# Projections of a cross-attention layer: keys of all batches in one run of tiles, query tiles between key tiles, the second head group's keys loaded within the stage

## The diff under test

The context comes in as one matrix of 6404 rows in the order text of batches 0 and 1, image of all four batches, text of batches 2 and 3, and is cut into 51 tiles of one kind each (21 of text, 9 of image of which the last has 4 rows, 21 of text). Each has one group for keys and one for values, so there are 16 + 2 x 51 = 118 groups. Step i of one loop does query tile i (while there are any) and key tile i-1. Only the first row tile of the input is loaded ahead of the query weight, and weights of text come before those of the image. A weight's raw copy lies where its low part is then written. The score tiles for the maxima go between the groups, three in a step from step 27 on, and the maxima of head group 0 are done two steps ahead of the end. Queries and keys of head group 1 are loaded from step 31 on, to addresses that the image weights have left. Loads of keys and values are cut in more pieces, to follow the new order in DRAM. Each engine's waits on the end of the stage move to one helper, which ScalarE and VectorE call in the attention's step 2.

The diff, cut to its core (buffers of the attention get their addresses ahead of those of the stage; the loops of ScalarE and GpSimd follow the same order of steps):

```diff
+NCOL = NB * NK
+NU = 51
...
-    KHd = nc.dram_tensor("KHd", (NB, D, NKP), F32).ap()
-    KLd = nc.dram_tensor("KLd", (NB, D, NKP), F32).ap()
-    Vd = nc.dram_tensor("Vd", (NB, NK, D), F32).ap()
+    KHd = nc.dram_tensor("KHd", (D, NCOL), F32).ap()
+    KLd = nc.dram_tensor("KLd", (D, NCOL), F32).ap()
+    Vd = nc.dram_tensor("Vd", (NCOL, D), F32).ap()
...
+    TEXT_AT = (0, NTXT, 2 * NTXT + NB * NIMG, 3 * NTXT + NB * NIMG)
+    IMAGE_AT = [2 * NTXT + NIMG * b for b in range(NB)]
+
+    def tile_at(u):
+        return 128 * u if u < 30 else 128 * u - 124
+
+    def tile_rows(u):
+        return 4 if u == 29 else 128
+
+    def of_image(u):
+        return 21 <= u < 30
...
+    NIT = NU + 2
+    MM, TR = [], [("x", 0)]
+    for i in range(NIT):
+        MM += [("q", i)] if i < NT else []
+        MM += [("k", i - 1), ("v", i - 1)] if 0 <= i - 1 < NU else []
+        TR += [("x", i + 1)] if i + 1 < NT else []
+        TR += [("q", i - 1)] if 0 <= i - 1 < NT else []
+        TR += [("k", i - 2)] if 0 <= i - 2 < NU else []
...
+    def units_behind(i):
+        return min(64, 3 * max(0, i - 26))
...
+    wraw = sb(p1r, "wraw", [128, 2, 2, 2, 4, D], F32)
+    sb(p1r, "between", [128, 4, D], F32)
+    craw = sb(p1r, "craw", [128, 3, 4, 256], F32)
+    p1r.close()
     p1 = ExitStack()
+    W = sb(p1, "W", [128, 2, 2, 2, 4, D], F32R)
...
+        def load_chunk(n):
+            c0, c1 = chunk_cols(n)
+            if n >= 3:
+                sp.wait_ge(p_mm, chunk_done(n - 3))
+            sp.dma_start(craw[:, n % 3, :, 0:c1 - c0], ap["ctxT"].rearrange("(k p) s -> p k s", p=128)[:, :, c0:c1]).then_inc(s_ctx[n % 3], 16)
...
+        load_x(0, 0, 1)
...
+        load_weight(qraw, "q_wT", s_wq)
+        load_x(1, 1, 4)
+        load_chunk(0)
+        load_weight(wraw[:, 1, 0, 1], "k_wT", s_wt[0])
+        load_bias(s_bq, ((QB, "q_b"), (QNW, "norm_q_w")))
+        load_weight(wraw[:, 1, 1, 1], "v_wT", s_wt[1])
+        load_bias(s_bt, ((KB, "k_b"), (KNW, "norm_k_w"), (VB, "v_b")))
+        load_x(2, 4, 8)
+        load_chunk(1)
+        load_x(3, 8, 16)
+        load_chunk(2)
+        sp.wait_ge(a_wh, 1)
+        sp.wait_ge(d_wl, 1)
+        load_weight(qraw, "k_img_wT", s_wi[0])
+        load_weight(wraw[:, 0, 1, 1], "v_img_wT", s_wi[1])
+        load_bias(s_bi, ((KIB, "k_img_b"), (KINW, "norm_k_img_w"), (VIB, "v_img_b")))
+        for i in range(NIT):
...
+            if i == 19:
+                for j in range(2):
+                    sp.wait_ge(s_qst[j], 256)
+                    sp.wait_ge(s_st[j], 32 * 3)
+                load_keys(0, 0)
+                load_queries(0)
+            if i == 27:
+                for j in range(2):
+                    sp.wait_ge(s_st[j], 32 * 6)
+                load_keys(0, 1)
+            if i == 31:
+                sp.wait_ge(a_ind, 16)
+                sp.wait_ge(p_mm, mm_no["v", 29] + 1)
+                sp.dma_start(Kst[1][96:100].bitcast(F32), Kst[0][96:100].bitcast(F32)).then_inc(s_ind1, 16)
+                load_queries(1)
+                load_keys(1, 0)
+                load_keys(1, 1)
+            if 0 <= i - 1 < NU:
+                store_values(i - 1)
+            if i == 51:
+                store_mrow(0)
+            u = i - 2
+            if 0 <= u < NU and (u % 2 or u == NU - 1):
+                store_keys(u // 2)
...
+        x_across(0)
+        for i in range(NIT):
+            u = i - 1
+            if i + 1 < NT:
+                x_across(i + 1)
+            if i < NT:
+                if i == 0:
                     pe.wait_ge(a_wh, 1)
                     pe.wait_ge(d_wl, 1)
+                pe.wait_ge(a_tr, tr_no["x", i] + 1)
+                pe.wait_ge(d_tr, tr_no["x", i] + 1)
+                project(("q", i), 128, xqh[:, i % 2], xql[:, i % 2], Wqh, Wql)
+            if 0 <= u < NU:
+                project_keys(u, 0)
+            units(i, 0)
+            if 0 <= i - 1 < NT:
+                pe.wait_ge(d_qn, i)
+                pe_transposed(qf[:, (i - 1) % 2, :], 128, tr_no["q", i - 1])
+            if 0 <= u < NU:
+                project_keys(u, 1)
+            units(i, 1)
+            if 0 <= i - 2 < NU:
+                pe.wait_ge(d_kn, i - 1)
+                r = tile_rows(i - 2)
+                pe_transposed(kf[:r, (i - 2) % 3, :], r, tr_no["k", i - 2])
+            units(i, 2)
+            if i == 50:
+                pe.wait_ge(d_mn, 4)
+                pe.wait_ge(d_ra, 63)
+                pe_mrow(0)
...
+        for i in range(NIT):
+            u = i - 1
+            if i + 1 < NT:
+                x_low(i + 1)
+            if i + 3 < NT:
+                if i + 3 == 4:
+                    ln_finish(2)
+                if i + 3 == 8:
+                    ln_finish(3)
+                centred(i + 3)
+            if i < NT:
+                q_add(i)
+            for k in {0: (4, 5, 6, 7), 1: (8, 9), 2: (10, 11), 3: (12, 13), 4: (14, 15)}.get(i, ()):
+                ln_stats(k)
+            if i < NT:
+                q_variance(i)
+            if 0 <= u < NU:
+                k_add(u)
+            if i < NT:
+                q_scale(i)
+            units(i, 0)
+            if 0 <= u < NU:
+                k_variance(u)
+            if 0 <= i - 1 < NT:
+                q_low(i - 1)
+            units(i, 1)
+            if 0 <= u < NU:
+                k_scale(u)
+                v_add(u)
+            if 0 <= i - 2 < NU:
+                k_low(i - 2)
+            units(i, 2)
+            if i == 49:
+                dve_negated(0, 64)
+            if i == 50:
+                dve_mrow(0, 0)
...
     def sp_attend():
-        sp.wait_ge(p_tr, 84)
-        sp.wait_ge(a_dup, 4)
-        sp.wait_ge(d_dup, 4)
-        sp.wait_ge(g_cl, NCH)
-        for i in range(2):
-            sp.wait_ge(s_st[i], 128 + 32 * 14)
-            sp.wait_ge(s_v[i], 16 * 26)
+        all_projected(sp)
         load_values(0)
-        sp.wait_ge(a_ind, 16)
-        sp.dma_start(Kst[1][96:100].bitcast(F32), Kst[0][96:100].bitcast(F32)).then_inc(s_ind1, 16)
-        load_keys(1, 0)
-        load_queries(1)
-        load_keys(1, 1)
```

More of the change, by code:

```diff
@@ L143, in program, with chunk_cols, chunk_done @@
     s_out = sem("s_out")
[L146 to L161, removed]
+    TEXT_AT = (0, NTXT, 2 * NTXT + NB * NIMG, 3 * NTXT + NB * NIMG)
[14 more added lines that the diff above has]
+        TR += [("k", i - 2)] if 0 <= i - 2 < NU else []
+    NMM, NTR = len(MM), len(TR)
+    mm_no = {x: n for n, x in enumerate(MM)}
+    tr_no = {x: n for n, x in enumerate(TR)}
+    TR4 = 54
     def tr_bank(n):
-        return (6, 7, 0, 1)[n % 4] if n < 30 else (6, 7)[n % 2]
+        return (6, 7, 0, 1)[n % 4] if n < TR4 else (6, 7)[n % 2]
     def tr_before(n):
[L167 to L175, removed]
+        return n - 4 if n < TR4 else n - 2
+    def chunk_cols(n):
+        u1 = min(2 * n + 1, NU - 1)
+        return tile_at(2 * n), tile_at(u1) + tile_rows(u1)
+    def chunk_done(n):
+        return mm_no["v", min(2 * n + 1, NU - 1)] + 1
+    def units_behind(i):
+        return min(64, 3 * max(0, i - 26))
     CH = [(0, 512), (512, 1024), (1024, NTXT), (NTXT, NKP)]
@@ new lines, in program @@
+    P = [sb(p2, f"P{i}", [128, 4, LQ], F32) for i in range(4)]
+    fill = sb(p2, "fill", [128, 88], F32)
+    Qst.append(sb(p2, "Qst1", [128, 4, LQ], F32R))
+    Vg = [sb(p2, "Vg0", [128, NKT, 128], F32), Vg1]
+    Qst.append(sb(p2, "Qst2", [128, 4, LQ], F32R))
+    sacc = sb(p2, "sacc", [128, 4, LQ], F32)
+    aTh = sb(p2, "aTh", [128, 4, LQ], F32R)
+    aTl = sb(p2, "aTl", [128, 4, LQ], F32R)
+    Woh = sb(p2, "Woh", [128, 4, D], F32R)
+    Wol = sb(p2, "Wol", [128, 4, D], F32R)
+    rt2 = sb(p2, "rt", [128, 2, D], F32)
@@ L221, in program, with w_of, all_projected @@
     xflat = xn[96:100].rearrange("p a b -> p (a b)")
     obb = bias[:, QB, :]
-    def chunk_width(c):
-        return 256 if c < 6 else 65
+    qraw = wraw[:, 0, 0, 1]
+    def w_of(u, kv, part):
+        return W[:, 0 if of_image(u) else 1, kv, part]
+    def all_projected(engine):
+        engine.wait_ge(p_mm, NMM)
+        engine.wait_ge(d_mm, NMM)
+        engine.wait_ge(p_tr, NTR)
+        engine.wait_ge(a_tr, NTR)
+        engine.wait_ge(d_tr, NTR)
+        engine.wait_ge(g_cl, NCH)
+        for i in range(2):
+            engine.wait_ge(s_st[i], 32 * (NCH // 2))
+            engine.wait_ge(s_v[i], 16 * ((NU + 1 - i) // 2))
@@ L233, in load_queries @@
     def load_queries(G):
         for p0, d in ((0, QHd), (32, QLd), (64, QHd)):
[L235 to L328, removed]
-        store_chunk(NCH - 1)
@@ L357, in pe_project, with x_across, project @@
     def pe_project():
-        m = 0
-        pe.wait_ge(s_const, 48)
-        for i in range(-1, 17):
-            k = i + 1
-            if k < 16:
-                pe.wait_ge(d_xn, k + 1)
-                pe_transposed(xn[:, k % 2, :], 128, tr_of_x(k))
-            k = i
-            if 0 <= k < 16:
-                if k == 0:
+        def x_across(k):
+            pe.wait_ge(d_xn, k + 1)
```

(226 more changed lines are left out.)

430 lines of the change are left out of this document (137 added, 293 removed).

## The computation

```
def attention(q, k, v):
    scores = jnp.einsum('bqhd,bkhd->bhqk', q, k) * scale
    probs = jax.nn.softmax(scores, axis=-1)
    return jnp.einsum('bhqk,bkhd->bqhd', probs, v)

q = rms_norm(linear(x, q_w, q_b), norm_q_w)             # x: layernorm of the input
k = rms_norm(linear(ctx_txt, k_w, k_b), norm_k_w)
v = linear(ctx_txt, v_w, v_b)
k_img = rms_norm(linear(ctx_img, k_img_w, k_img_b), norm_k_img_w)
v_img = linear(ctx_img, v_img_w, v_img_b)
out = linear(attention(q, k, v) + attention(q, k_img, v_img), o_w, o_b)
x = x + tanh(g_xattn) * out                             # then the feed-forward layer
```

## Where the time went without the edit

| | |
|---|---|
| median of 3 runs | 1934.03 us (1932.63 to 1937.67) |
| profiled execution | 1934.19 us, span 1932.9 us |
| PE (TensorE matmul) busy | 1814.4 us, 94% |
| DVE (VectorE) busy | 1194.6 us, 62% |
| ACT (ScalarE) busy | 831.2 us, 43% |
| POOL (GpSimd) busy | 897.9 us, 46% |
| matmuls in the stretch 25 to 100 us | 265, PE busy 57.1 us |
| matmuls in the stretch 300 to 400 us | 475, PE busy 100.0 us |
| matmuls in the stretch 480 to 490 us | 5, PE busy 0.8 us |

### Profiler output for the unedited kernel

How to read it: one execution, slowest core, us unless ns; L and a number is a source line. 1 busy time by engine, 2 the same in 40 slices (tenths; PEclk the granted TensorE clock), 3 DMA queues, 4 the chain that set the end, 5 groups by cost and what they waited for, 6 DMA issues and landing times. The chain is left out here.

```text
span 1932.9 us, 25466 instructions
## 1 busy us (share of the span) xinstructions
PE 1814.4 (94%) x9202; PEld 1142.2 (59%) x9202; DVE 1194.6 (62%) x2297; ACT 831.2 (43%) x1544; POOL 897.9 (46%) x337
## 2 busy tenths in 40 slices
PE   5789999997799999999999999998789899999999
PEld 4577778885344444444454444442466677888777
DVE  5755567673667776777767777773555445444455
ACT  3443323233355554556545555557122135555211
POOL 1221211111456665467646666567043346777452
PEclk9999999998899999999999999999899999999999
DMA  6454845444644444344434444222132348788442
GB/s 201 148 169 150 217 143 174 142 149 133 155 113 129 129 129 129 69 115 117 119 98 130 129 129 129 42 71 78 38 120 77 120 144 270 256 269 275 142 126 88
DMA packets 165406, 268.78 MB, mean 139 GB/s; under 512 B 16377, under 2 KB 102169, under 8 KB 164765
## 3 DMA queue, kind: packets, MB, share of 16 engines
q1 hardware_dynamic: 160160, 250.37, 43.9%
q0 software_dynamic: 5120, 16.78, 2.6%
HBM read 194.10 MB, written 105.95 MB: 155 GB/s over the span
## 5 line engine op out<-in xcount | busy, mean ns | idle before, releaser
L576 DVE TENSOR_REDUCE mp<-ps 128x1 f32<-128x512 f32 (+2 forms) x1024 | 528.0, 569 | 179.5 <-PE ps L349 174.3
L1027 ACT ACTIVATE P<-ps 128x512 f32<-128x512 f32 (+1 forms) x832 | 448.2, 597 | 353.6 <-PE ps L892 343.5
L1202 POOL TENSOR_TENSOR sacc<-sacc,P 128x2048 f32<-128x2048 f32 x80 | 368.6, 4608 | 93.1 <-ACT P L1027 84.5
L349 PE MATMUL ps<-Kst,Qst 96*128 96x512 f32 (+2 forms) x1024 | 378.4, 385 | 18.2 <-DMA Qst<-QHd 12.4
L349 PEld LDWEIGHTS ps<-Kst,Qst 96*128 96x128 f32 x1024 | 192.2, 189 | 274.8 <-DVE mp L576 211.5
L892 PE MATMUL ps<-Qst,Kst 100*128 100x512 f32 (+1 forms) x832 | 324.7, 412 | 18.0 <-ACT P L1027 11.9
L846 PE MATMUL ps<-P,Vg 128*32 128x512 f32 (+2 forms) x1792 | 239.2, 608 | 0.0
L892 PEld LDWEIGHTS ps<-Qst,Kst 100*128 100x128 f32 (+1 forms) x832 | 152.3, 187 | 88.2 <-issue 37.2
L711 POOL TENSOR_TENSOR cl<-raw,ch 128x1024 fp32r<-128x1024 f32 (+1 forms) x28 | 60.9, 2177 | 279.8 <-ACT ch L472 279.8
L47 PE MATMUL ps<-Whs,ch 128*128 128x512 f32 (+1 forms) x448 | 181.5, 405 | 2.2 <-issue 2.2
L49 PE MATMUL ps<-Whs,cl 128*128 128x512 f32 (+1 forms) x448 | 176.8, 395 | 0.0
(11 more groups left out here) (228 smaller groups left out, 3017.5 us busy)
## 6 DMA issues: line engine op xcount, KB each, us to landing
gur<-in_w_gate_up SPq DMA_DIRECT2D x23, 1024.0 KB, 7.4
Kst<-KHd SPq DMA_DIRECT2D x32, 640.0 KB, 7.9
raw<-in_ctxT SPq DMA_DIRECT2D x24, 512.0 KB, 4.1
Vd<-vf SPq DMA_DIRECT2D x48, 256.0 KB
KHd<-sth SPq DMA_DIRECT2D x24, 512.0 KB, 3.3
KLd<-stl SPq DMA_DIRECT2D x24, 512.0 KB, 4.8
Vg<-Vd SPq DMA_DIRECT2D x16, 768.0 KB
dnr<-in_w_down SPq DMA_DIRECT2D x23, 512.0 KB
```

The lines of the kernel that those rows point to most:

```text
L349: pe.matmul(ps[:, bank, 0:c1 - c0], Qst[G % 3][0:96, j, 128 * qt:128 * qt + 128], Kst[G % 2][0:96, j, c0:c1], start=True, stop=True).then_ ...
L576: dve.reduce_max(mp[:, 4 * qt + j, c:c + 1], ps[:, bank, 0:c1 - c0], AX.X).then_inc(d_ra, 1)
L1027: act.activation(P[slot(G, kt)][:m, j, :], ps[:m, 2 + (e - 1) % 3, :], ACT.Exp, scale=SCALE).then_inc(a_exp, 1)
L1202: pool.tensor_tensor(sacc[:], x[:], P[slot(G, kt)][:], ALU.add).then_inc(g_sum, 1)
```

## On the chip

New time over old: 0.9705, so faster.

The changed kernel takes 1878.53 us (median; 1877.5 to 1880.17) against 1935.53 us (1932.63 to 1937.67) before: ratio 0.9705, 95% interval 0.969 to 0.9721, about 57 us faster. The forecast was 79 us less, 1855 us. The profiled execution has a span of 1876.7 us and a mean granted clock of 0.979.

The account below looks back on a forecast made before the run. TensorE was taken to bound most of the projection stage. Savings of 28 + 28 + 5 + 18 = 79 us, all on PE's path, gave 1855 us, range 1836 to 1874 us.

Parts of the forecast that it names:

- Ten groups fewer, 28 us: Projection stage: 118 instead of 128 groups of 12 matmuls, 2.84 us each where PE is saturated, save 28 us.
- Interleaving fills the gaps of the query chain, 28 us, taken as 28% of some 100 us: Query stretch: key groups between query groups fill PE's idle time, read at 50 to 75 us, saving 28 us.
- The start, 5 us: Start of the kernel: one input tile instead of four ahead of the query weight, but text weights too; 5 us gained.
- The hand-over, 12.4 and 6.1 us, 18 us in all: Hand-over to attention: PE's waits for second-group queries (12.4 us) and rows of maxima (6.1) go, 18 us; values' wait stays.
- Attention and feed-forward layer keep their times: After the projections: attention proper and the feed-forward layer take as long as before.
- VectorE with two chains as the way to a slower kernel: Projection stage: in-order VectorE, carrying two chains with ScalarE round trips, could lengthen steps, giving about 1949 us; slower 0.03.

Follow-up runs that it names:

- the second trace of the changed kernel: Profiled execution of the changed kernel run again without edits, as control on another chip: median 1870.89 us, ratio 0.9661 to the kernel before.
- the trace in which that wait was 2.1 us: Changed kernel with VectorE's statistics of input tiles 4 to 7 moved from step 0 to step 1: 1867.8 us, ratio 0.9644 to the kernel before.
- the first trace: Profiled execution of the changed kernel, unedited, in its first set of runs: median 1878.53 us, ratio 0.9705 to the kernel before.

## Afterwards

### Why the prediction was wrong

The direction held, and so did the term for fewer groups; the sum didn't: 57 us measured, 79 forecast, below the range.

The main cause of the 57 us is the projection stage, which ends 48.8 us earlier. It comes apart by runs as follows.

- Packing the keys saved ten groups of matmuls. Computing ten groups twice in the changed kernel moved the stage's end back by 23.2 to 25.0 us.
- Key tiles now go between the query tiles. With the query tiles put first again the stage ended at 422.7 us, and with the tiles interleaved at 408.3 us, both without the long stall named below: 14.4 us.
- With the query tiles first the stage still ended 40.8 us earlier than in the kernel before (463.5 us), of which packing explains 23 to 25. So 16 to 18 us came with other parts of the rewrite, which no run took alone. Two of them show in the traces. Eight copies of weights by ScalarE no longer stand between the query tiles, where each was followed by a wait of PE of 1 to 2 us. And four waits of PE behind the small loads of indicator rows, 4.2 us, are gone in that variant.
- A new stall at 222 us took 6.4 us back (4.6 us against the second trace of the changed kernel).

In the waits: PE's idle time from 50 to 250 us was 22.1 us before, 15.0 of it among the query tiles, and 5.1 us after, and the granted clock of 50 to 150 us went from 0.92 and 0.91 to 1.00. The hand-over to the attention gave 12.6 us more, and 5.2 us were lost behind it.

Point by point:

- *Ten groups fewer, 28 us.* Right in kind, 3 to 5 us too many: 23 to 25 us by the groups that were computed twice.
- *Interleaving fills the gaps of the query chain, 28 us, taken as 28% of some 100 us.* This step failed most: interleaving was worth 14.4 us. The share of idle time was read in one window of 25 us; the 100 us from 50 to 150 us had 17.5 us of it, not 28. Interleaving and the start were to bring 33 us together, and the stage's 48.8 us less the measured packing leave 24 to 26 us: the 14.4 of interleaving and the 16 to 18 of the other parts, less the 6.4 of the new stall. The forecast also left out what its moved loads would stand in front of. At 222 us PE stood for 5.1 us, since a load of 6 KB stood behind 2.7 MB of keys and queries and held up ScalarE, VectorE and PE in turn; at 302 us it stood for 2.7 us behind the loads of the second head group. With the key loads moved behind the small ones the stage ended 4.6 to 6.4 us earlier.
- *The start, 5 us.* Failed: by 50 us PE had done 7 groups against 6 but half as many transposes, and the clock of the window 25 to 50 us was 0.80 (0.93 before). One input tile came early, but the text weights' low parts now pace the start: PE waited 4.8 us for GpSimd's. Even in the trace in which that wait was 2.1 us the stage ended only 0.8 us earlier.
- *The hand-over, 12.4 and 6.1 us, 18 us in all.* The mechanism was right for the first and wrong for the second. With the second group's loads put back behind the stage PE waited 13.4 us again. Of the 6.1 us for the row of maxima 3.4 stayed, and what was gained there went into another wait: before, PE didn't wait for the values at the first value product, and in the changed kernel it waited 3.6 us for them. With the row stored first its wait was gone and that for the values was 5.7 us. In all three the first value product came 14.6 us behind the projections. The forecast took the values' wait to be there already and to stay as it was; 12.6 us were to be had. And the early loads cost 3.7 to 5.5 us inside the projections.
- *Attention and feed-forward layer keep their times.* The steady attention did: five windows of 114 and 160 us behind the fourth value group held the same matmuls, with PE's busy time within 0.1 us. The rest was 5.2 us longer in the first trace, 2.8 in the second, at a clock of 0.84 and 0.79 around 1250 us; but with the queries first and with ten groups doubled it took 1425.2 and 1425.5 us against 1426.9 before the change. Whether the change has a part in it is open.
- *VectorE with two chains as the way to a slower kernel.* It didn't come: with both chains PE was busy for the whole of 50 to 150 us.

The sum of what is missing: 61 us forecast and 48.8 found in the stage, 18 and 12.6 at the hand-over, 0 and -5.2 behind it; that is 12.2, 5.4 and 5.2 us, the 22.8 us between the forecast 79 and the 56.2 of the traces.

### What to carry to other kernels

Where a change moves large loads forward, list the small loads that will be issued right behind them, and who waits for those in order: here moving one burst three steps back brought the stage's end 5 to 6 us forward. Before adding up two waits of one stretch, ask what the engine will wait for once the first is gone: here the wait for the values took the place of that for the row, and moving one store alone showed it. To price removed work, do it twice in the new kernel: it gives the slope in place. And when a kernel is rewritten as a whole, put one part back at a time: what stays unexplained (here 16 to 18 us) is then visible.

### What the runs showed of the hardware

A small load isn't quick for being small: 6 KB issued 3 us behind 2.7 MB from the same issuing engine were read 13.3 us after their issue. In the kernel before, with no such burst ahead, four loads of the same kind were being read 1.8 to 1.9 us after their issue, and with the large loads moved away the reader waited 0.4 us.

PE's pauses cost more than their length. In the changed kernel's window 216 to 226 us, with the pause of 5.1 us in it, the granted clock was 0.66, so for part of it TensorE ran at 1.2 GHz instead of 2.4; in the window 420 to 430 us of the hand-over it was 0.50. And the clock around 1250 us, with PE busy 19.3 of 20 us, was 0.79 or 0.84 in some executions and 1.00 in others, with no pause in the rows that explains it.
